# A four-layer kernel: local attention mixes its weights during the last gather, and attention with sinks takes its halves in another order

## Chip, cores and metric

One core of a Trainium2 chip runs the whole program once. The metric is the device time of one execution in microseconds, the median of three runs; the lower the better.

## What is computed

Twelve sublayers in a row work on a residual of 2 x 1024 tokens by 128 values, `x = x + f(layernorm(x))`, some with a factor 0.5. Three of them matter here.

```python
# the 8-expert layer (twice): x is normalised, the two best of 8 experts by the gate, gelu MLPs
w, idx = top_k(softmax(xn @ gate_w), 2); w = w / sum(w)
output = sum_e cw[e] * (gelu(xn @ w1[e] + b1[e]) @ w2[e] + b2[e]) + residual
# local attention: 16 heads of 64, blocks of 16 queries, a window of blocks, w_th mixes heads
attn = einsum('gh,bhnij->bgnij', w_th, softmax(sim)); out = attn @ v; return out @ w_out + b_out
# attention with sinks: 8 heads of 16, 4 key heads, window 128, the first 4 tokens always seen
allowed = (j <= i) & ((j < SINKS) | (j >= i - WINDOW + 1)); attn = softmax(where(allowed, scores, -inf))
```

## The kernel before

The residual stays in SBUF as 16 tiles of 128 tokens, four to a chunk of 512. Each sublayer is a class with one method for each engine (`tensor` for PE, `vector` for DVE, `scalar` for ACT, `gpsimd` for POOL). An engine runs the methods of a part's sublayers one after the other, in the order written by hand, and waits on semaphores for the others. So a wait also holds up all that is written behind it on that engine. There are four parts, with a barrier between them; the first holds `moe1`, `window`, `moe2` and `routed1`, the third `fp4_1`, `sinks` and `fp4_2`.

**The 8-expert layer** (`Moe`) sorts the tokens of each batch by expert, runs 23 slot tiles a batch through PE, stores the results to DRAM (L274 onwards in `sync`), and POOL gathers them back with 16 indirect DMAs a batch (`gather`, L277 to L283). DVE's `combine` (L570 to L578) multiplies each gathered row by its weight and adds it to the residual. Batch 0 is combined while batch 1's slots run; batch 1 (the last batch, 16 additions) only after its gather. `hand_over=True` leaves the last batch's gather to the next stage; before, only `moe2` has it.

**Local attention** (`Window`) first makes two sets of weights. `product` (L715 to L722; four calls) multiplies query by key weights a head, to `w_g`. `mix(c)` (L724 to L734; eight calls) needs DVE to multiply the output weights by the 16 head factors into `w_mix` (L999 to L1004, two buffers; call c waits until PE has used call c-2's) and PE to multiply them by the value weights, summed over the eight calls in banks 1 to 5; ACT copies the sums to `w_m` (L958 to L961), which only `project` needs, late in a round. The residual is normalised in four chunks (`normed`). Then 16 rounds g, of 64 queries by 2 each way, run: queries, scores (banks 1 to 4, the same as the sums of `mix`), mask, maximum, shift, exponential, sum, transposes, mean keys, projection. PE leads them.

**Attention with sinks** (`Sinks`) works in 16 rounds u, one tile of 128 tokens each. Two quads of four heads: the scores of quad 0 lie in banks 0 and 1, of quad 1 in banks 2 and 3. DVE's `masked(u, q)` (L2366 to L2379) evicts a quad with its mask and takes the maximum; ACT's `exps(u, q)` follows. A quad is divided by its sum on DVE in `normalised` (L2381 to L2392) or on POOL, for which DVE makes the inverse in `inverse` (L2394 to L2397) and POOL multiplies (L2060 to L2068). PE transposes the probabilities pair by pair (L2158 to L2168), ACT copies them out (`probs_T`, L2266 to L2270) with the next round's `exps(u + 1, 0)` between the second pair and the third, then copies the sinks (L2284), and only then may PE make `output(u - 1)` (L2196 to L2203). In some rounds a `slot` holds a piece of the projection of the next chunk, on PE and DVE; `NORM_AT` puts the normalisation of chunks 2 and 3 (L2316) into rounds 2 and 6.

Of the kernel before, what the change touches and what calls it, by code (L numbers as in the profile page):

```python
# [20 lines left out]
ALU = mybir.AluOpType  # L21
# [4 lines left out]
D = 128  # L26
# [156 lines left out]
class Moe:  # L183
# [101 lines left out]
    def take_over(self, pool, chain, summed):  # L285

        K, S, nc = self.K, self.S, self.K.nc
        b = BATCH - 1
        self.gather(pool, b)
        pool.wait_ge(self.gathered[b], 16 * 2 * M_TILES)  # L290
        pool.wait_ge(S.bias_added, CHUNKS)
        for half in range(2):
            x = K.x_chunk(2 * b + half)
            at = slice(half * CT, (half + 1) * CT)
            for k in range(2):
                pairs = K.m_pairs[:, b, k, at, :]
                chain(nc.gpsimd.tensor_tensor(pairs, pairs, spread(K.m_w[:, b, k, at], D), ALU.mult))
            for k in range(2):
                chain.settle()
                i = nc.gpsimd.tensor_tensor(x, x, K.m_pairs[:, b, k, at, :].rearrange("p t d -> p (t d)"), ALU.add)  # L300
                if k:
                    i.then_inc(summed, 1)
                else:
                    chain(i)

# [323 lines left out]
SUB = 128  # L629
# [11 lines left out]
class Window:  # L641
# [3 lines left out]
    def __init__(self, K, name):  # L645
        self.K, self.S = K, semaphores(K.sem, name, self.SEMS)

        uses = [("g", 0), ("g", 1), ("ln", 0), ("g", 2), ("g", 3)] + [("q", 0, j) for j in range(Q_USES)]
# [17 lines left out]
    def buffers(K):  # L666
        K.w_xT = K.scratch(BATCH * PADDED).rearrange("p (b n) -> p b n", b=BATCH)
# [3 lines left out]
        both = K.scratch(2 * WH * SUB)  # L671
        K.w_yT = both.rearrange("p (r h n) -> p r h n", r=2, h=WH)
        K.w_mix = both.rearrange("p (r h o) -> p r h o", r=2, h=WH)
# [3 lines left out]
        K.w_g = K.scratch(WH * D).rearrange("p (h d) -> p h d", h=WH)  # L677
        K.w_m = K.scratch((WH + 1) * D).rearrange("p (h d) -> p h d", h=WH + 1)
# [7 lines left out]
    def gpsimd(self, pool):  # L686
        loop(pool, CHUNKS, lambda k: ln_rstd(self.K, self.S, pool, k))
# [13 lines left out]
    def tensor(self, pe):  # L701
# [22 lines left out]
        def mix(c):  # L724

            if c == 0:
                pe.wait_ge(S.masked, 1)
# [8 lines left out]
        def scores(g, blocks):  # L736

            if blocks[0] == 0:
                if g:
                    pe.wait_ge(S.masked, g)  # L740
                pe.wait_ge(S.keys_ready, g + 1)
                pe.wait_ge(S.misc_used, self.misc["q", g, Q_USES - 1] + 1)
# [67 lines left out]
        normed(0)  # L810
        product(2)
        product(3)
        pe.wait_ge(S.zeroed, 1)
# [16 lines left out]
        queries(1, 2)  # L830
        queries(1, 3)
        pe.wait_ge(S.m_ready, 2)
# [39 lines left out]
    def scalar(self, act):  # L872
# [68 lines left out]
        product(0)  # L941
        product(1)
        normed(0)
        product(2)
        product(3)
        act.wait_ge(S.zeroed, 1)
        gather_keys(0)
        for j in range(Q_USES):
# [6 lines left out]
        queries(1, 0)  # L955
        queries(1, 1)
        exp(0)
        act.wait_ge(S.mix_used, CHUNKS_V)  # L958
        nc.scalar.activation(K.w_m[:, WH, :], K.bank[5][:, 0:D], ACT.Copy).then_inc(S.m_ready, 1)
        nc.scalar.activation(K.w_m[:, 0:WH, :].rearrange("p (n h) d -> p n (h d)", n=4),  # L960
                             K.psum[:, CHUNK:5 * CHUNK].rearrange("p (n x) -> p n x", n=4), ACT.Copy).then_inc(S.m_ready, 1)  # L961
        queries(1, 2)
        queries(1, 3)
# [26 lines left out]
    def vector(self, dve):  # L990
# [57 lines left out]
        mix(0)  # L1048
        mix(1)
        normed(1)  # L1050
        masked(0)
        normed(2)
        mix(2)
        normed(3)
        mix(3)
        largest(0)
        mix(4)
        shifted(0)
        mix(5)
        normalised(0)  # L1060
        mix(6)
        mix(7)
# [941 lines left out]
class Sinks:  # L2004
# [48 lines left out]
    def gpsimd(self, pool):  # L2053
# [6 lines left out]
        def normalised(u):  # L2060
            pool.wait_ge(S.inverted, u + 1)
            quad, r = slice(QUAD, 2 * QUAD), u % 2
            if u >= 2:
# [3 lines left out]
                .then_inc(self.probs_ready[1], 1)  # L2067
            nc.gpsimd.tensor_tensor(p, p, spread(K.s_inv[:, r, quad], S_WIN), ALU.mult).then_inc(self.probs_ready[1], 1)  # L2068
# [8 lines left out]
    def tensor(self, pe):  # L2077
# [78 lines left out]
        def transposes(u):  # L2156
            for g in range(S_PAIRS):
                pe.wait_ge(self.probs_ready[g // 2], (u + 1) * (1 + g // 2))  # L2158
# [138 lines left out]
    def vector(self, dve):  # L2297
# [58 lines left out]
        def sinks(u):  # L2356
            kind = min(u % S_TILES, 2)
            dve.wait_ge(S.sink_done, u + 1)
            if u >= 2:
                dve.wait_ge(self.probs_ready[0], u - 1)  # L2360
                dve.wait_ge(self.probs_ready[1], 2 * (u - 1))
# [19 lines left out]
        def normalised(u):  # L2381
            quad = slice(0, QUAD)
            dve.wait_ge(S.exp_done, 2 * u + 1)
# [4 lines left out]
            for h in range(QUAD):  # L2388
# [3 lines left out]
                .then_inc(self.probs_ready[0], 1)  # L2392

        def inverse(u):  # L2394
            quad = slice(QUAD, 2 * QUAD)
            dve.wait_ge(S.exp_done, 2 * u + 2)
# [26 lines left out]
        for u in range(TILES):  # L2423
            normalised(u)
            slot(u - 1, 2)
            inverse(u)
            if u in self.NORM_AT:
                normalise(self.NORM_AT[u])
            if u + 1 < TILES:
                masked(u + 1, 0)  # L2430
# [7 lines left out]
            if u + 1 < TILES:  # L2438
                masked(u + 1, 1)
# [728 lines left out]

def moe_routed(K, moe, routed):
# [8 lines left out]
    (lambda K: Moe(K, "moe1"), lambda K: Window(K, "window"), lambda K: moe_routed(K, "moe2", "routed1")),  # L3178
# [144 lines left out]
```

## Time and profile before

| what | us |
|---|---|
| median of three runs (2019.95 to 2023.99) | 2022.16 |
| the profiled execution's own time | 2022.84 |
| its span, first to last instruction | 2021.0 |
| PE busy in the span | 1621.0 (80%) |
| DVE busy | 1198.6 (59%) |
| ACT busy | 897.6 (44%) |
| POOL busy | 369.1 (18%) |

The page cuts the span into 40 slices of 50.5 us. PE's busy share reads 9 or 10 tenths in most, but 3 in the slice from 152 us and 6 to 8 in those from 1061 to 1364 us; the granted clock is low in the same slices. The first is the change from the 8-expert layer to local attention, the second is attention with sinks. A time in a row counts from the span's start; a row of the timeline gives start, length, engine, line, operation, what it writes and reads, how many instructions were merged (one matmul of 32-bit data makes two), and in brackets how long the engine was idle before it and what ended that.

### The profile page before, as it was taken

The page shows a single profiled execution, that of the slowest core. Times are in us where ns is not written, and L with a number is a line of the kernel's source. Part 1 is how long each engine was busy: PE and PEld are TensorE (multiplying, and loading weights), DVE is VectorE, ACT ScalarE, POOL GpSimd, SP SyncE. Part 2 cuts the span into 40 slices and gives each one's busy share as a digit, 9 for nine tenths or more (in the row PEclk, how much of TensorE's full clock was granted, in tenths as well). Part 3 has the DMA queues.
Part 4 walks back from the last instruction along what each step waited for, and adds up shares of the span by engine and source line. Part 5 has one row for each costly group of instructions (what it writes and reads, how often), then busy time and mean ns, then how long its engine had stood idle before and what let it go on. Part 6 is the DMA issues. An engine that isn't in the chain of part 4 may idle for free. (4 is left out here: it accounts for less than half of the span.)

```text
span 2021.0 us, 28229 instructions
## 1 busy us (share of the span) xinstructions
PE 1621.0 (80%) x9467; PEld 1031.3 (51%) x9467; DVE 1198.6 (59%) x2598; ACT 897.6 (44%) x2027; POOL 369.1 (18%) x399
## 2 busy tenths in 40 slices
PE   3993899999499897599466878866674989999967
PEld 2893588887399564366344555544441222222224
DVE  6343465554634667775975554459457777878713
ACT  1671244442167335132323444543321777878852
POOL 4333000000423500000221110112120122222220
PEclk9996999999589899699676666558776899999988
DMA  9311000000031100000000000000004131110000
GB/s 363 107 53 30 1 1 1 1 1 1 21 103 53 30 1 1 0 1 1 0 0 1 1 1 1 1 1 1 1 16 126 41 79 42 41 41 2 2 1 21
DMA packets 47127, 60.01 MB, mean 30 GB/s; under 512 B 4688, under 2 KB 41616, under 8 KB 44688
## 3 DMA queue, kind: packets, MB, share of 16 engines
q1 hardware_dynamic: 42896, 49.87, 8.4%
q0 software_dynamic: 4096, 8.40, 1.4%
q8 instruction: 78, 1.28, 0.3%
q14 instruction: 57, 0.47, 0.1%
HBM read 34.33 MB, written 17.63 MB: 26 GB/s over the span
## 5 line engine op out<-in xcount | busy, mean ns | idle before, releaser
L3035 DVE TENSOR_REDUCE scratch<-psum 128x1 f32<-128x1024 f32 x256 | 300.6, 1219 | 84.5 <-PE psum L2858 84.5
L2995 ACT ACTIVATE scratch<-psum 128x512 f32<-128x512 f32 x512 | 273.0, 600 | 66.6 <-PE psum L2886 65.6
L2886 PE MATMUL psum<-w_moe,scratch 75*128 75x512 bf16 x512 | 164.3, 393 | 13.2 <-DMA w_moe<-dense_max 9.5
L2899 PE MATMUL psum<-scratch 128*32 128x512 f32 x1024 | 139.0, 615 | 0.7 <-ACT scratch L2995 0.7
L2886 PEld LDWEIGHTS psum<-w_moe,scratch 75*128 75x128 bf16 x512 | 39.8, 97 | 185.6 <-ACT scratch L2995 128.2
L452 ACT ACTIVATE scratch<-psum,w_moe 128x128 f32<-128x128 f32 x368 | 105.1, 368 | 41.6 <-PE psum L377 41.4
L2857 PE MATMUL psum<-scratch,w_moe 64*128 64x512 bf16 x256 | 91.6, 412 | 24.9 <-DVE scratch L3035 13.0
L883 ACT ACTIVATE scratch<-psum 128x512 f32<-128x512 f32 (+1 forms) x88 | 50.6, 595 | 136.5 <-PE psum L789 83.3
L1042 DVE COPY scratch<-psum 128x512 f32<-128x512 f32 x64 | 44.0, 687 | 104.4 <-PE psum L769 104.3
L377 PE MATMUL psum<-scratch 128*128 128x128 f32 x736 | 101.6, 282 | 2.5 <-DVE scratch L599 1.6
L1262 ACT ACTIVATE scratch<-psum 128x512 f32<-128x512 f32 x72 | 43.0, 597 | 133.7 <-PE psum L1196 133.6
L393 PE MATMUL psum<-w_moe,scratch 128*128 x736 | 98.8, 276 | 3.6 <-ACT scratch L452 3.0
L2263 ACT ACTIVATE scratch<-scratch 128x260 f32<-128x260 f32 x128 | 63.7, 500 | 83.9 <-DVE scratch L2379 83.9
L377 PEld LDWEIGHTS psum<-scratch 128*128 128x128 f32 x736 | 92.6, 198 | 4.5 <-DVE scratch L599 4.0
L1214 PEld LDWEIGHTS psum<-w_routed,scratch 128*128 128x128 f32 x576 | 75.4, 191 | 33.3 <-issue 27.3
L393 PEld LDWEIGHTS psum<-w_moe,scratch 128*128 128x128 f32 x736 | 89.5, 191 | 5.4 <-issue 4.9
L2790 POOL TENSOR_TENSOR scratch<-normed,scratch 128x16 f32<-128x16 f32 x16 | 46.5, 2906 | 239.7 <-ACT normed L2987 239.7
L282 POOL DMA_INDIRECT scratch<-moe_out,scratch x64 | 61.5, 961 | 125.0 <-DMA moe_out<-scratch 106.5
L1195 PE MATMUL psum<-scratch,w_routed 128*128 128x512 f32 x144 | 76.1, 610 | 3.0 <-DVE scratch L1357 1.6
L789 PEld LDWEIGHTS psum<-scratch 128*128 128x128 f32 x512 | 67.2, 197 | 20.4 <-issue 10.3
L1214 PE MATMUL psum<-w_routed,scratch 128*128 128x128 f32 x576 | 76.1, 275 | 0.3
L1196 PE MATMUL psum<-scratch,w_routed 128*128 128x512 f32 x144 | 75.3, 605 | 0.0
(371 smaller groups left out, 3392.3 us busy)
## 6 DMA issues: line engine op xcount, KB each, us to landing
moe_out<-scratch SPq DMA_DIRECT2D x8, 512.0 KB, 3.3
dense_parts<-scratch SPq DMA_DIRECT2D x8, 384.0 KB, 3.5
w_moe<-dense_parts SPq DMA_DIRECT2D x16, 192.0 KB
scratch<-dense_parts SPq DMA_DIRECT2D x16, 192.0 KB
moe_slots<-residual SPq DMA_DIRECT2D x2, 1472.0 KB, 15.3
w_window<-in_window SPq DMA_DIRECT2D x1, 2372.5 KB, 14.8
w_routed<-in_routed SPq DMA_DIRECT2D x1, 2248.0 KB, 19.8
w_moe<-in_moe SPq DMA_DIRECT2D x1, 2133.0 KB, 9.2
```

The lines of the kernel that those rows point to most:

```text
L377: i = nc.tensor.matmul(K.bank[3 + n % 2][:, h * P:(h + 1) * P], K.m_expert[:, n % 2, h * P:(h + 1) * P], K.m_slot_T[:, n % 2, :], start=Tr ...
L393: i = nc.tensor.matmul(K.bank[5 + n % 2][:, 0:D], K.m_hidden[:, n % 2, h * P:(h + 1) * P], w2[:, bass.ds(e * (HC * D) + h * D, D)], start= ...
L452: i = nc.scalar.activation(K.m_hidden[:, n % 2, h * P:(h + 1) * P], K.bank[3 + n % 2][:, h * P:(h + 1) * P], ACT.Gelu, bias=K.w.moe_b1[:, ...
L789: i = nc.tensor.matmul(bank[:, n * SUB:(n + 1) * SUB], K.w_g[:, 4 * j + n, :], K.w_xT[:, batch, at:at + SUB], start=True, stop=True)
L1195: nc.tensor.matmul(K.bank[2 + n % 2], wg, K.r_xT[:, c, :], start=True, stop=True)
L1196: nc.tensor.matmul(K.bank[4 + n % 2], wu, K.r_xT[:, c, :], start=True, stop=True).then_inc(S.gate_up_done, 1)
L1214: i = nc.tensor.matmul(out_bank[c % 2][:, t * P:(t + 1) * P], K.r_hidden[:, n % 2, t * P:(t + 1) * P], w, start=(j == 0 and t == 0), stop= ...
L2857: nc.tensor.matmul(bank, K.e_query[0:E_TILE, n, h, q:q + P], K.e_key[0:E_TILE, n, h, 0:CHUNK], start=True, stop=True)
L2886: nc.tensor.matmul(K.bank[4 + e % 3], K.e_key[rows, n, h, kt * P:(kt + 1) * P], K.e_query[rows, n, h, half * CHUNK:(half + 1) * CHUNK], st ...
L2899: m = nc.tensor.matmul(K.bank[7][32 * h:32 * h + 32, :], K.e_quad[:, q % 2, kt, h, :], K.e_prob[:, g % 2, h, :], start=(kt == 0), stop=(kt ...
L2995: nc.scalar.activation(K.e_prob[:, g % 2, h, :], K.bank[4 + (QUAD * g + h) % 3], ACT.Exp, scale=E_D ** -0.5)\
L3035: nc.vector.tensor_reduce(K.e_max[:, w % 2, column:column + 1], K.psum[:, 2 * (at % 2) * CHUNK:2 * (at % 2 + 1) * CHUNK], AXX, ALU.max, ne ...
```

## The change

It makes `moe1` hand over its last batch, and moves work in `Window` and `Sinks`.

```diff
+    def combine_last(self, dve, ch):
+        dve.wait_ge(self.gathered[b], 16 * 2 * M_TILES)
+        for k in range(2):
+            for t in range(M_TILES):
+                ch(nc.vector.scalar_tensor_tensor(out=x, in0=K.m_pairs[:, b, k, t, :], scalar=K.m_w[:, b, k, t:t + 1], in1=x,
+            ch.settle()
...
     def buffers(K):
+        both = K.scratch(2 * WH * SUB)
+        K.w_g = K.scratch(WH * D).rearrange("p (h d) -> p h d", h=WH)
+        K.w_m = K.scratch((WH + 1) * D).rearrange("p (h d) -> p h d", h=WH + 1)
...
     def gpsimd(self, pool):
+        self.moe.gather(pool, BATCH - 1)
         loop(pool, CHUNKS, lambda k: ln_rstd(self.K, self.S, pool, k))
...
         def mix(c):
-            if c == 0:
-                pe.wait_ge(S.masked, 1)
...
         product(0)
         product(1)
-        normed(0)
+        mix(0)
         product(2)
         product(3)
+        for c in range(1, CHUNKS_V):
+            mix(c)
+        normed(0)
...
         scores(0, range(GB))
         normed(1)
-        mix(0)
         normed(2)
-        mix(1)
         keys_T(0)
-        mix(2)
         normed(3)
-        mix(3)
-        queries(1, 0)
-        mix(4)
-        queries(1, 1)
-        for c in range(5, CHUNKS_V):
-            mix(c)
-        queries(1, 2)
-        queries(1, 3)
-        pe.wait_ge(S.m_ready, 2)
+        for j in range(Q_USES):
+            queries(1, j)
...
+        for c in range(CHUNKS_V):
+            mix(c)
+        self.moe.combine_last(dve, ch)
         normed(0)
...
         normed(1)
+        normed(2)
         masked(0)
-        normed(2)
-        mix(2)
+        largest(0)
+        shifted(0)
         normed(3)
...
         def normalised(u):
-            quad, r = slice(QUAD, 2 * QUAD), u % 2
+            quad, r = slice(0, QUAD), u % 2
...
         for u in range(TILES):
+            inverse(u)
+            if u + 1 < TILES:
+                masked(u + 1, 0)
             normalised(u)
             slot(u - 1, 2)
-            inverse(u)
             if u in self.NORM_AT:
                 normalise(self.NORM_AT[u])
             if u + 1 < TILES:
-                masked(u + 1, 0)
+                masked(u + 1, 1)
             slot(u, 0)
...
             if u + 2 < TILES:
                 sinks(u + 2)
-            if u + 1 < TILES:
-                masked(u + 1, 1)
             slot(u, 1)
```

The new places in the scratch memory keep `w_mix`, `w_g` and `w_m` off the gathered rows. ACT's copies of the sums of `mix` now stand before its first `normed`, and `scores(0)` waits for them. In `Sinks` the quads change places: POOL now divides quad 0 and DVE quad 1, and the waits of PE and DVE follow.

DVE, from the last slot tile of `moe1` into `Window`, before (in `after` lines below L306 have moved by 1 to 13; L610 is the slot's copy, L577 the combine, L126 to L150 the normalisation, L1003 `mix`):

```order
L610 COPY scratch<-psum 128x128
L577 SCALAR_TENSOR_TENSOR residual<-scratch,residual 128x128 x16
L126 BN_STATS ln_stats<-residual 128x6 x4
L130 BN_AGGR ln_moments<-ln_stats 128x2 x4
L132 TENSOR_SCALAR ln_var_eps<-ln_moments 128x4
L150 TENSOR_SCALAR normed<-residual,ln_moments,ln_rstd 128x128 x4
L1046 MEMSET scratch 128x2x31
L1047 MEMSET scratch 128x2
L1003 TENSOR_TENSOR scratch<-w_window 128x2048 x2
L126 BN_STATS ln_stats<-residual 128x6 x4
L130 BN_AGGR ln_moments<-ln_stats 128x2 x4
L132 TENSOR_SCALAR ln_var_eps<-ln_moments 128x4
```

and now (L622 the slot's copy, L1005 `mix`, L314 `combine_last`):

```order
L622 COPY scratch<-psum 128x128
L1005 TENSOR_TENSOR scratch<-w_window 128x2048 x8
L314 SCALAR_TENSOR_TENSOR residual<-scratch,residual 128x128 x16
L126 BN_STATS ln_stats<-residual 128x6 x4
L130 BN_AGGR ln_moments<-ln_stats 128x2 x4
L132 TENSOR_SCALAR ln_var_eps<-ln_moments 128x4
L150 TENSOR_SCALAR normed<-residual,ln_moments,ln_rstd 128x128 x4
L1051 MEMSET scratch 128x2x31
L1052 MEMSET scratch 128x2
```

The eight multiplications of `mix` stand ahead of the combine, not behind it.

PE at the same place, before (L720 `product`, L711 the transposes of `normed`, L789 queries, L745 scores, L730 and L732 `mix`):

```order
L393 MATMUL psum<-w_moe,scratch 128x128
L720 MATMUL psum<-w_window 128x128 x8
L711 MATMUL psum<-w_const,normed 128x128 x4
L720 MATMUL psum<-w_window 128x128 x8
L789 MATMUL psum<-scratch 128x128 x16
L745 MATMUL psum<-scratch 128x65 x16
L711 MATMUL psum<-w_const,normed 128x128 x4
L730 MATMUL psum<-scratch,w_window 128x512 x4
L732 MATMUL psum<-w_window 128x128
```

and now (L733 `product`, L741 and L743 `mix`, seven of the eight calls after the second `product`):

```order
L405 MATMUL psum<-w_moe,scratch 128x128
L733 MATMUL psum<-w_window 128x128 x8
L741 MATMUL psum<-scratch,w_window 128x512 x4
L743 MATMUL psum<-w_window 128x128
L733 MATMUL psum<-w_window 128x128 x8
L741 MATMUL psum<-scratch,w_window 128x512 x4
L743 MATMUL psum<-w_window 128x128
```

All of `mix` comes ahead of the first transposes.

DVE in round u = 1 of attention with sinks, before (L2329 to L2334 a rotation in a slot, L2384 to L2391 `normalised`, L2397 `inverse`, L2372 to L2379 `masked`, L2402 the update, L2362 the sinks):

```order
L2329 TENSOR_TENSOR scratch<-psum,w_sinks 128x512
L2384 RECIPROCAL scratch<-scratch 128x4
L2390 TENSOR_SCALAR scratch<-scratch 128x256 x4
L2391 TENSOR_TENSOR scratch<-scratch 128x16
L2331 TENSOR_TENSOR scratch<-psum,w_sinks 128x512
L2334 TENSOR_TENSOR scratch<-scratch 128x512
L2397 RECIPROCAL scratch<-scratch 128x4
L2372 TENSOR_TENSOR scratch<-psum,w_sinks 128x2x256 x2
L2377 TENSOR_REDUCE scratch<-scratch 128x4
L2379 TENSOR_SCALAR scratch<-scratch 128x4
L2329 TENSOR_TENSOR scratch<-psum,w_sinks 128x512
L2402 TENSOR_TENSOR residual<-psum,residual 128x128
```

and now (L2394 `inverse`, L2369 to L2376 `masked`, L2381 to L2388 `normalised`, L2328 and L2331 the rotation):

```order
L2394 RECIPROCAL scratch<-scratch 128x4
L2369 TENSOR_TENSOR scratch<-psum,w_sinks 128x2x256 x2
L2374 TENSOR_REDUCE scratch<-scratch 128x4
L2376 TENSOR_SCALAR scratch<-scratch 128x4
L2381 RECIPROCAL scratch<-scratch 128x4
L2387 TENSOR_SCALAR scratch<-scratch 128x256 x4
L2388 TENSOR_TENSOR scratch<-scratch 128x16
L2328 TENSOR_TENSOR scratch<-psum,w_sinks 128x512
L2331 TENSOR_TENSOR scratch<-scratch 128x512
L2369 TENSOR_TENSOR scratch<-psum,w_sinks 128x2x256 x2
L2374 TENSOR_REDUCE scratch<-scratch 128x4
L2376 TENSOR_SCALAR scratch<-scratch 128x4
```

The inverse and the eviction of quad 0 come ahead of the rotation, which waits for PE, and the eviction of quad 1 comes at the round's end no longer.

## Rows read from the trace of the kernel before

**Rows 1.** POOL and DVE: start, length (us), line, out<-in, [idle before <-releaser], 175 to 190 us

```profile
177.44 0.94 POOL L282 DMA_INDIRECT scratch<-moe_out,scratch  x1 [0.30 <-issue]
...
179.97 5.29 DVE L577 SCALAR_TENSOR_TENSOR residual<-scratch,residual 128x128 f32<-128x128 f32 x16 [24.51 <-DMA scratch<-moe_out,scratch]
...
188.17 1.12 DVE L150 TENSOR_SCALAR normed<-residual,ln_moments,ln_rstd 128x128 f32<-128x128 f32 x4 [1.17 <-POOL ln_rstd L141]
```

**Rows 2.** PE in order of time, from 155 to 262 us

```profile
155.06 1.71 PE L720 MATMUL psum<-w_window 64*128 64x128 f32 x16
...
193.47 5.93 PE L789 MATMUL psum<-scratch 128*128 128x128 f32 x32
...
200.18 3.76 PE L745 MATMUL psum<-scratch 128*128 128x65 f32 x32 [0.78 <-ACT scratch L883]
...
209.58 3.60 PE L730 MATMUL psum<-scratch,w_window 128*128 128x512 f32 x8
...
235.13 5.40 PE L730 MATMUL psum<-scratch,w_window 128*128 128x512 f32 x8 [4.45 <-DVE scratch L1003]
...
246.54 0.65 PE L758 MATMUL psum<-w_const,scratch 128*65 128x128 f32 x4 [0.35 <-ACT scratch L960]
```

**Rows 3.** DVE in order of time, 205 to 235 us, and its first closing addition

```profile
209.23 2.29 DVE L1003 TENSOR_TENSOR scratch<-w_window 128x2048 f32<-128x2048 f32 x1 [0.26 <-PE psum L732]
...
230.08 1.24 DVE L1031 TENSOR_REDUCE scratch<-scratch 128x16 f32<-128x1040 f32 x1 [5.90 <-ACT scratch L918]
...
231.64 1.24 DVE L1035 TENSOR_TENSOR scratch<-scratch 128x1040 f32<-128x1040 f32 x1
...
504.37 1.88 DVE L1079 TENSOR_TENSOR residual<-residual,psum 128x512 f32<-128x512 f32 x3 [4.66 <-PE psum L805]
```

**Rows 4.** ACT in order of time, 185 to 230 us

```profile
190.56 0.60 ACT L883 ACTIVATE scratch<-psum 128x512 f32<-128x512 f32 x1 [4.12 <-PE psum L711]
...
227.68 1.28 ACT L918 ACT_TABLE_LOAD   x1
```

**Rows 5.** Stretches from 193 and 235 us: length, PE, PEld, DVE, ACT, POOL busy, granted clock, DMA

```profile
193.00:197.00 4.00, 4.00 (x19) 3.78 (x19) 2.69 (x13) 1.84 (x6) 1.01 (x1) 0.50 0.00 0
...
235.00:239.00 4.00, 3.87 (x5) 1.65 (x6) 2.28 (x2) 0.00 (x0) 0.00 (x0) 0.57 0.00 0
```

**Rows 6.** Waits of the attention with sinks: total us, times, longest us

```profile
PE psum L2168 <- POOL scratch L2068: 8.8, 5, 2.8
...
PEld psum L2140 <- DVE scratch L2372: 8.6, 15, 2.0
```

**Rows 7.** PE in order of time in that stage, four of its sixteen rounds

```profile
1105.01 1.45 PE L2168 MATMUL psum<-w_const,scratch 128*128 128x128 f32 x8
...
1108.96 1.74 PE L2168 MATMUL psum<-w_const,scratch 128*128 128x128 f32 x8 [2.50 <-POOL scratch L2068]
...
1112.86 0.68 PE L2203 MATMUL psum<-w_sinks,scratch 128*128 128x128 f32 x4 [0.24 <-ACT scratch L2284]
...
1194.73 3.62 PE L2168 MATMUL psum<-w_const,scratch 128*128 128x128 f32 x16
...
1202.88 1.19 PE L2203 MATMUL psum<-w_sinks,scratch 128*128 128x128 f32 x4 [4.42 <-ACT scratch L2284]
...
1307.33 3.64 PE L2168 MATMUL psum<-w_const,scratch 128*128 128x128 f32 x16
...
1313.16 0.68 PE L2203 MATMUL psum<-w_sinks,scratch 128*128 128x128 f32 x4 [2.08 <-ACT scratch L2284]
...
1327.18 0.72 PE L2203 MATMUL psum<-w_sinks,scratch 128*128 128x128 f32 x4 [2.26 <-ACT scratch L2284]
...
1335.51 1.97 PE L2168 MATMUL psum<-w_const,scratch 128*128 128x128 f32 x8 [1.17 <-POOL scratch L2068]
```

**Rows 8.** DVE and POOL in order of time in that stage, line 2316 twice

```profile
1074.37 1.11 DVE L2316 TENSOR_SCALAR normed<-residual,scratch 128x128 f32<-128x128 f32 x4
...
1107.01 1.89 POOL L2068 TENSOR_TENSOR scratch<-scratch 128x1024 f32<-128x1024 f32 x1
...
1194.11 2.66 DVE L2316 TENSOR_SCALAR normed<-residual,scratch 128x128 f32<-128x128 f32 x4
```

**Rows 9.** Line 282, the gathers: ns min/median/max, first and last start

```profile
L282 POOL DMA_INDIRECT scratch<-moe_out,scratch x64: 940/945/1299, 112.9 to 680.5; - x64
```

More of the change, by code:

```diff
@@ L643, with __init__ @@
                       " exp_done soft_ready probs_T_done probs_T_ready y_done y_ready out_done final_done final_used")
-    def __init__(self, K, name):
-        self.K, self.S = K, semaphores(K.sem, name, self.SEMS)
-        uses = [("g", 0), ("g", 1), ("ln", 0), ("g", 2), ("g", 3)] + [("q", 0, j) for j in range(Q_USES)]
+    def __init__(self, K, name, moe):
+        self.K, self.S, self.moe = K, semaphores(K.sem, name, self.SEMS), moe
+        uses = [("g", 0), ("g", 1), ("g", 2), ("g", 3), ("ln", 0)] + [("q", 0, j) for j in range(Q_USES)]
         uses += [("ln", 1), ("ln", 2), ("keys", 0), ("ln", 3)] + [("q", 1, j) for j in range(Q_USES)]
@@ L666, in buffers @@
     def buffers(K):
+        both = K.scratch(2 * WH * SUB)
+        K.w_yT = both.rearrange("p (r h n) -> p r h n", r=2, h=WH)
+        K.w_mix = both.rearrange("p (r h o) -> p r h o", r=2, h=WH)
+        K.w_g = K.scratch(WH * D).rearrange("p (h d) -> p h d", h=WH)
+        K.w_m = K.scratch((WH + 1) * D).rearrange("p (h d) -> p h d", h=WH + 1)
         K.w_xT = K.scratch(BATCH * PADDED).rearrange("p (b n) -> p b n", b=BATCH)
@@ L939, in project @@
             evacuate(u, K.w_outT[:, g // STEPS, at:at + SUB], bank(u)[:, 0:SUB], bias=K.w.w_bias)
-        product(0)
-        product(1)
+        for j in range(4):
+            product(j)
+        act.wait_ge(S.mix_used, CHUNKS_V)
+        nc.scalar.activation(K.w_m[:, WH, :], K.bank[5][:, 0:D], ACT.Copy).then_inc(S.m_ready, 1)
+        nc.scalar.activation(K.w_m[:, 0:WH, :].rearrange("p (n h) d -> p n (h d)", n=4),
+                             K.psum[:, CHUNK:5 * CHUNK].rearrange("p (n x) -> p n x", n=4), ACT.Copy).then_inc(S.m_ready, 1)
         normed(0)
-        product(2)
-        product(3)
         act.wait_ge(S.zeroed, 1)
@@ L954, in scalar @@
         normed(3)
-        queries(1, 0)
-        queries(1, 1)
         exp(0)
[L958 to L963, printed above, removed]
+        for j in range(Q_USES):
+            queries(1, j)
         for g in range(GROUPS_N):
@@ L2381, in normalised @@
         def normalised(u):
-            quad = slice(0, QUAD)
-            dve.wait_ge(S.exp_done, 2 * u + 1)
+            quad = slice(QUAD, 2 * QUAD)
+            dve.wait_ge(S.exp_done, 2 * u + 2)
             ch(nc.vector.reciprocal(K.s_inv[:, u % 2, quad], K.s_sum[:, u % 2, quad]))
@@ L2387, in normalised @@
                 dve.wait_ge(S.sinks_T_done, u - 1)
-            for h in range(QUAD):
+            for h in range(QUAD, 2 * QUAD):
                 p = K.s_prob[:, u % 2, h, 0:S_WIN]
```

41 lines of the change are left out of this document (18 added, 23 removed).

## The prediction

> **What bounds the kernel now.** I read the 40 slices of the page first. PE is full in most of them and thin in two places, and the change touches both. There I read the timeline of each engine, the waits, and last the windows for the granted clock.
>
> *The gap before local attention.* DVE's combine starts at 179.97 after an idle time of 24.51, so DVE has had nothing to do since 155.46, until the last gathered row landed. The combine takes 5.29 and ends at 185.26; the normalised tiles follow 4.03 later, at 189.29 [rows 1]. PE's `product` needs no tokens and runs at 155.06, its queries only at 193.47 [rows 2]. In between PE waits for nothing but this chain. All eight calls of `mix` come behind it, between the first scores and the loop: PE needs 3.60 for one call and DVE 2.29 [rows 2, 3], and the last ones even make PE wait for DVE, 4.45 before 235.13. The loop of 16 rounds starts at 246.54 [rows 2]; from there to the first closing addition at 504.37 [rows 3] a round takes (504.37 - 246.54) / 16 = 16.1.
>
> *Attention with sinks.* A steady round takes 14.0 (1327.18 - 1313.16), and from the first transposes to `output` 5.83 (1313.16 - 1307.33) [rows 7]. Two kinds of round are worse. In three of them (u = 1, 4, 8) the second pair of transposes waits for POOL, as 2.50 at 1108.96; POOL's 1.89 [rows 8] starts late because its inverse stands on DVE behind a rotation that waits for PE. From transposes to `output` it is 7.85 there (1112.86 - 1105.01). In rounds 2 and 6, where the normalisation of a chunk stands ahead of `masked(u + 1, 0)`, it is 8.15 (1202.88 - 1194.73), and `output` waits 4.42 for ACT [rows 7]. POOL's tardiness costs PE 8.8 in five waits [rows 6].
>
> **Part one: `mix` in the gap.** DVE starts at 155.46 instead of idling, and its first call is done near 157.8. PE makes one call in 3.7 (3.60 and a small product of 0.1, an estimate). From 157.9 eight calls and the second `product` of 1.7 [rows 2] need 8 x 3.7 + 1.7 = 31.3, which is more than the gap: PE is done at 189.2. DVE's two buffers tie its last call to the end of PE's sixth, 157.9 + 6 x 3.7 + 1.7 = 181.8, so DVE is free only at 184.1. The gather has landed by 179.97, so the combine now starts 4.1 late and ends at 189.4. This is the price of the edit, since the combine is queued behind `mix` on DVE, and all of PE waits for the combine.
>
> From there the chain, step by step with rows of before:
> - normalised at 189.4 + 4.03 = 193.4 (ACT's five copies of the sums end before that, with some 4 us of room).
> - ACT's copy of the transposes, +1.87 (191.16 against 189.29) [rows 1, 4]: 195.3.
> - queries up to scores, +6.7 (200.18 - 193.47): 202.0; scores +3.76 [rows 2]: 205.8.
> - DVE's `normed(2)` is now ahead of the first mask, behind PE's transposes of `normed(1)` (0.65, as the row at 246.54; 1.12 for DVE) [rows 1, 2]: 207.6.
> - mask, maximum, shift, three passes over 128 x 1040 at some 1.2 [rows 3]: 211.1; they no longer stand between calls of `mix`.
> - `normed(3)`, 4.03 at most, and its copy, 1.87: 217.0.
> - ACT's table and exponential until DVE's sum, 230.08 - 227.68 = 2.40 [rows 3, 4]: 219.4; sum and division until 232.88, 2.8 [rows 3]: 222.2.
>
> So the loop starts near 222.3 and not at 246.54: 24.2 earlier. It then starts on a PE that has been waiting. Behind the idle 4.45 at 235.13 the granted clock was 0.57 for the next 4 us [rows 5], and that call took 5.40 in place of 3.60: 1.8 is lost [rows 2]. Before, the loop came behind PE at work; I take the same 1.8 for its cold start. The queries ran at 0.50 before [rows 5], and they come behind an idle time of some 4 us still, so I leave them as they are. Gain 24.2 - 1.8, say **22**. Bounds: the cold start between 0 and 4 (twice the row), the steps behind the scores 4 too long or too short: 14 to 26. The gathers beside `mix` are free in this sum: 16 of them start 1.24 apart (0.94 and 0.30 of idle [rows 1]), and over both layers the median is 945 ns, the longest 1299 [rows 9].
>
> A row speaks against that last step. DVE's four normalisations take 2.66 at 1194.11, but 1.11 alone at 1074.37 [rows 8]; POOL's multiplication of two SBUF tiles is running beside the slow one. DVE and POOL can hold each other up, and `mix` and the gathers now share 26 us. The Trainium skill, page "SBUF — State Buffer", section "Who interferes with whom", says that a DVE instruction with two SBUF inputs, as `mix` is, contends with a GpSimd instruction that reads SBUF, under an exclusive lock; it also infers that descriptor generation, which writes, is not starved by that. By the first sentence rival B below would come true, by the second my sum. No row here shows a gather beside a product of two SBUF tiles, so I keep both.
>
> **Part two: the halves of attention with sinks.** The inverse and `masked(u + 1, 0)` now come ahead of the rotation and of the normalisation, so POOL and ACT get theirs at the round's start.
> - Rounds 1, 4 and 8 become steady from transposes to `output`: 3 x (7.85 - 5.83) = 6.0.
> - Rounds 2 and 6: 2 x (8.15 - 5.83) = 4.6. I take 3.2, since POOL now has the quad that PE transposes first and multiplies it in 1.89 [rows 8] where DVE, to judge by its 1.11 for four tiles half as wide [rows 8], would need less; I put 0.7 a round on that, an estimate.
> - The last round's wait for POOL, 1.17 at 1335.51 [rows 7]: 1.2.
> - PE's weight loads of the scores wait 8.6 in 15 rounds for the eviction of quad 1 [rows 6], which is now earlier; since the same chain (transposes, copies, exponentials, copies, sinks, `output`, update, scores) goes round whoever is first, I take 1.5.
> - In the first round POOL is later than DVE was: -1.0.
>
> Together 10.9, say **11**. Bounds: 0, if the chain over PE and ACT takes all of it back; 19, if the 8.6 and the 4.6 come whole.
>
> **The sum.** 22 + 11 = 33. The profiled execution took 2022.84; 2022.84 - 33 = 1989.8. The median of the runs lies 0.7 below that execution: I predict 1989.5, about 1.6% faster.
>
> **Rivals.**
> - *B, gathers wait for `mix`.* If a gather can't run while DVE multiplies, one fits before 161.6, three fit while PE makes its second `product` and the second call, and one into each gap of 1.4 (3.7 - 2.3) of the last four calls: 8 by 184.1. The other eight start 1.24 apart, the last at 192.8, and it lands 2.5 later, as 179.97 - 177.44 [rows 1]. Combine at 195.3 in place of 184.1: 11.2 worse, 2000.7. For it: the row of 2.66; against it: a gather reads a short list of indices and nothing more. 15%.
> - *C, the order of the halves brings nothing.* ACT's work of a round is the same, and `output` waits for ACT in steady rounds too (2.08 and 2.26 [rows 7]). What POOL's wait gives up, ACT's takes. 2022.84 - 22 - 0.7 = 2000.1. 13%.
> - *D, shorter chains everywhere.* 19 in the second part and 26 in the first: 2022.84 - 45 - 0.7 = 1977.1. 8%.
> - *E, the other side.* Before, eight calls of `mix` stood close ahead of the loop, and PE came into it at full clock. Now it starts behind a chain of waits, at half. If it stayed at the lower level, a PE-led round of 16.1 would lose as the row at 235.13 does, 5.40 / 3.60, which is up to 8 a round. From the fifth round on (5 x 8 = 40) this eats the 33; at six rounds it is 15 slower than before, 2037. Against it: the lower clock of 235 to 239 lasted for one call. 3%.
>
> **How the numbers follow.** Forecast 61%, B 15%, C 13%, D 8%, E 3%. The forecast's own bounds (14 to 26, and 0 to 19) mostly lie within 1978 to 2000, D at their lower end and B and C at 2000 to 2001; with the 2 of play in those sums the range is 1976 to 2003. B and C together (2011) and E lie outside. A change of 0.2%, 4 us, is about what a measurement of this kernel can tell from none. Faster by more than that in all but E and a part of the unforeseen: 0.95; the same 0.02; slower 0.03.
>
> **What would show it.** In the profile after: eight DVE products of 2.3 from 155.5 to 184, gathers still 945 ns and 1.24 apart, the combine at 184 and ending near 189.4, the loop's first transposes near 222, and a clock back at full within its first round. In attention with sinks no wait of PE for POOL above 1 us in rounds 1, 4 and 8, the four normalisations near 1.1, and the three rounds about 2 shorter. Wrong would be: gathers stretched or thinned out between the products (B), waits of `output` for ACT that grew by what POOL's lost (C), or rounds of local attention over 16.1 (E).

## The result and the profile after

The changed kernel takes 1947.14 us (median of three runs, 1943.57 to 1950.43) against 2022.16: a ratio of 0.963, 95% interval 0.960 to 0.966. That is 75 less, where 33 was forecast, and below the low end of the range, 1976. The direction and both places were right, one of the two sizes was not.

| what | before | after |
|---|---|---|
| profiled execution's own time, us | 2022.84 | 1950.43 |
| start of local attention's loop | 246.54 | 226.97 |
| first closing addition of local attention | 504.37 | 484.69 |
| first `output` of attention with sinks | 1112.86 | 1084.83 |
| last `output` of attention with sinks | 1344.14 | 1268.77 |
| PE busy in the whole span | 1621.0 | 1573.6 |

So local attention gives 19.6 to 19.7, and attention with sinks 55.7 more (75.4 at its last `output`): 8.4 ahead of its first `output`, 47.3 from there to the last. 3.0 is given back in the stages behind it.

**The gap.** DVE in order of time (start, length, line; the brackets give the idle time before it), answering to [rows 1, 3]:

```profile
155.71 4.48 DVE L1005 TENSOR_TENSOR scratch<-w_window 128x2048 f32<-128x2048 f32 x2
...
171.15 2.29 DVE L1005 TENSOR_TENSOR scratch<-w_window 128x2048 f32<-128x2048 f32 x1 [1.36 <-PE psum L743]
...
182.12 2.29 DVE L1005 TENSOR_TENSOR scratch<-w_window 128x2048 f32<-128x2048 f32 x1 [1.36 <-PE psum L743]
...
189.26 4.41 DVE L314 SCALAR_TENSOR_TENSOR residual<-scratch,residual 128x128 f32<-128x128 f32 x16 [4.85 <-DMA scratch<-moe_out,scratch]
...
484.69 1.88 DVE L1076 TENSOR_TENSOR residual<-residual,psum 128x512 f32<-128x512 f32 x3 [4.36 <-PE psum L818]
```

DVE is free at 184.41, as forecast (184.1), and then idles 4.85 for the last gathered row. The gathers on POOL, beside [rows 9]:

```profile
166.66 0.94 POOL L282 DMA_INDIRECT scratch<-moe_out,scratch  x1 [0.30 <-issue]
167.91 2.70 POOL L282 DMA_INDIRECT scratch<-moe_out,scratch  x1 [0.30 <-issue]
170.91 0.94 POOL L282 DMA_INDIRECT scratch<-moe_out,scratch  x1 [0.30 <-issue]
172.16 2.10 POOL L282 DMA_INDIRECT scratch<-moe_out,scratch  x1 [0.30 <-issue]
...
186.79 0.94 POOL L282 DMA_INDIRECT scratch<-moe_out,scratch  x1 [0.30 <-issue]
```

Seven of the 16 take 1.98 to 2.70 instead of 0.94; each of them begins while a product runs. Together they are 9.1 longer, and the last of the 16 starts at 186.79 in place of 177.44 [rows 1]. The product of 171.15 ends at 173.44, and the gather of 172.16 ends 0.8 after it. But the gather of 170.91, which began 0.24 ahead of that product, took 0.94; three more like it did too. PE in order of time, beside [rows 2]:

```profile
189.01 0.38 PE L743 MATMUL psum<-w_window 128*128 128x128 f32 x2
197.74 1.09 PE L724 MATMUL psum<-w_const,normed 128*128 128x128 f32 x4 [8.35 <-DVE normed L150]
199.72 6.42 PE L802 MATMUL psum<-scratch 128*128 128x128 f32 x32 [0.89 <-ACT scratch L889]
...
226.97 0.60 PE L771 MATMUL psum<-w_const,scratch 128*65 128x128 f32 x4
```

PE's mixing ends at 189.4, as forecast (189.2). The whole loop in one window, after and (second fence) before; columns as in [rows 5]:

```profile
226.97:484.69 257.72, 252.26 (x1864) 218.53 (x1863) 136.84 (x154) 104.04 (x209) 0.00 (x0) 0.99 0.00 1
```

```profile
246.54:504.37 257.83, 252.28 (x1862) 218.84 (x1863) 136.86 (x154) 104.37 (x210) 0.00 (x0) 0.99 0.01 1
```

The loop costs the same, 257.7 and 257.8, at a clock of 0.99: no cold start was paid, and rival E is out. PE had been at work just before, from 219.94, on queries at a clock of 0.59.

**Attention with sinks.** First to last `output`, after and before:

```profile
1084.83:1268.77 183.94, 143.00 (x1130) 99.38 (x1130) 112.76 (x276) 98.73 (x315) 30.88 (x30) 0.75 0.00 1
```

```profile
1112.86:1344.14 231.28, 186.75 (x1130) 125.13 (x1131) 115.87 (x278) 100.71 (x315) 31.14 (x30) 0.63 0.00 1
```

PE is busy for 43.8 less with the same 1130 matmuls, and the time in which it does nothing goes only from 44.5 to 40.9. The gain of 47.3 stands in the profile as a higher clock, 0.75 for 0.63, not as shorter waits. Two rounds without a slot in the changed kernel, the second fence a steady round of before:

```profile
1193.72:1203.13 9.41, 6.13 (x76) 4.78 (x76) 6.89 (x16) 6.85 (x23) 2.07 (x2) 1.00 0.01 2
1228.10:1240.90 12.80, 10.44 (x75) 7.78 (x76) 7.17 (x17) 6.63 (x23) 2.07 (x2) 0.60 0.01 2
```

```profile
1299.13:1313.16 14.03, 11.36 (x76) 8.25 (x76) 7.16 (x17) 6.74 (x22) 2.07 (x2) 0.64 0.00 0
```

The same round takes 9.4 at the higher level of the clock and 12.8 at a mean of 0.60. Among the waits, one that I had left out of my rows is gone; before, then after (total, times, longest):

```profile
ACT scratch L2263 <- DVE scratch L2379: 83.9, 23, 5.5
```

```profile
PE psum L2165 <- POOL scratch L2065: 6.6, 4, 3.0
...
ACT scratch L2260 <- DVE scratch L2376: 4.7, 3, 3.6
```

ACT's exponentials waited 83.9 for DVE's maxima and now wait 4.7. In a steady round of before the update, the eviction of quad 1 right behind it, and the exponentials that wait 5.03 for its maximum are these rows:

```profile
1313.88 0.29 DVE L2402 TENSOR_TENSOR residual<-psum,residual 128x128 f32<-128x128 f32 x1 [4.83 <-PE psum L2203]
...
1315.18 1.28 DVE L2372 TENSOR_TENSOR scratch<-psum,w_sinks 128x512 f32<-128x512 f32 x2
...
1318.04 0.51 ACT L2263 ACTIVATE scratch<-scratch 128x260 f32<-128x260 f32 x1 [5.03 <-DVE scratch L2379]
```

PE's waits for POOL went only from 8.8 [rows 6] to 6.6, one of them 3.00 (in round 2).

### The profile page after: what moved, and what is told of

The parts are those of the page before. It is cut to its first block and busy times, and to the rows that moved or that the text cites. A ratio compares the mean times of both kernels' runs of the same rounds, so it can differ in the third digit from the quotient of the medians.

```text
span 1948.6 us, 28226 instructions
## 1 busy us (share of the span) xinstructions
PE 1573.6 (81%) x9467; PEld 1004.2 (52%) x9467; DVE 1195.1 (61%) x2598; ACT 895.3 (46%) x2027; POOL 377.7 (19%) x399
## 5 line engine op out<-in xcount | busy, mean ns | idle before, releaser
L389 PE MATMUL psum<-scratch 128*128 128x128 f32 x736 | 101.6, 283 | 2.4 <-DVE scratch L611 1.5
L282 POOL DMA_INDIRECT scratch<-moe_out,scratch x64 | 70.5, 1102 | 125.5 <-DMA moe_out<-scratch 107.1
L1211 PEld LDWEIGHTS psum<-w_routed,scratch 128*128 128x128 f32 x576 | 75.4, 192 | 33.3 <-issue 27.3
L802 PE MATMUL psum<-scratch 128*128 128x128 f32 x512 | 72.4, 290 | 1.0 <-ACT scratch L889 0.9
```

What stands on the lines that cost most here:

```text
L389: i = nc.tensor.matmul(K.bank[3 + n % 2][:, h * P:(h + 1) * P], K.m_expert[:, n % 2, h * P:(h + 1) * P], K.m_slot_T[:, n % 2, :], start=Tr ...
L802: i = nc.tensor.matmul(bank[:, n * SUB:(n + 1) * SUB], K.w_g[:, 4 * j + n, :], K.w_xT[:, batch, at:at + SUB], start=True, stop=True)
L1211: i = nc.tensor.matmul(out_bank[c % 2][:, t * P:(t + 1) * P], K.r_hidden[:, n % 2, t * P:(t + 1) * P], w, start=(j == 0 and t == 0), stop= ...
```

## Experiments

Theories at the start: in local attention, DVE's products stretch the gathers. In attention with sinks there is a *ring* that the change opens: `output`, update, sinks, eviction of quad 1, its exponentials, the inverse, POOL, transposes, `output`. Its rivals: POOL's early inverse and the quads' change of places (what my prediction costed), and the clock.

**The two halves.**

```diff
 window_half, against the changed kernel: class Sinks as before, so in its vector
         for u in range(TILES):
-            inverse(u)
-            if u + 1 < TILES:
-                masked(u + 1, 0)
             normalised(u)
             slot(u - 1, 2)
+            inverse(u)
...
 sinks_half, against the changed kernel: all but class Sinks as before, so
-    (lambda K: moe_window(K, "moe1", "window"), lambda K: moe_routed(K, "moe2", "routed1")),
+    (lambda K: Moe(K, "moe1"), lambda K: Window(K, "window"), lambda K: moe_routed(K, "moe2", "routed1")),
...
```

> Only the first half of the change: the weights of local attention are mixed during the gather, attention with sinks is as before. The trace of the changed kernel has the loop of local attention start at 226.97 in place of 246.54, and the marks behind it stay 20 ahead up to attention with sinks. Theory (the two halves add, and this one gives 20): 2002, and no change in the rounds of attention with sinks. Rival (an earlier start or another memory plan also shifts the later stages): under 1990 or over 2012.

> Only the second half: attention with sinks in its new order, all else as before. Theory (the halves add): 53 to 55 less than before, 1967 to 1970, with the stage's first to last output 184 as in the changed kernel, not 231. Rival (a part of the gain needs the first half): over 1980. My prediction for this half was 11, that is 2011.

Measured beside the kernel before (2024.08): `window_half` 2003.99, ratio 0.990 (0.989 to 0.992), its 15 rounds of attention with sinks 231.4 long as before. `sinks_half` 1964.31, ratio 0.971 (0.969 to 0.972), 177.2 from first to last `output`. So 20 and 60; they add to 80 where the whole change gave 75, and in `sinks_half` the stage is 6.7 shorter at a higher clock (mean 0.81 against 0.75) with the same instructions.

**What in the second half.**

```diff
 early_only, against the kernel before
             if u + 1 < TILES:
                 masked(u + 1, 0)
+                masked(u + 1, 1)
             slot(u, 0)
...
                 sinks(u + 2)
-            if u + 1 < TILES:
-                masked(u + 1, 1)
 late_second, against sinks_half
-            if u + 1 < TILES:
-                masked(u + 1, 1)
             slot(u, 0)
...
                 sinks(u + 2)
+            if u + 1 < TILES:
+                masked(u + 1, 1)
```

> The kernel before with one thing moved: DVE evicts quad 1 of the next tile right behind quad 0, ahead of the update, not behind the sinks; the quads keep their engines, the inverse and quad 0 stay behind the normalisation. Theory (a ring: output, update, sinks, eviction of quad 1, its exponentials, the inverse, POOL, the second pairs' transposes, output; the early eviction opens it): most of the 55, so 1967 to 1987. Rival (what counts is that POOL gets its inverse early and the quads change places): under 15, so 2007 or more.

> The second half of the change without that one thing: POOL has quad 0 and its inverse comes first, quad 0 is evicted ahead of the normalisation, but quad 1 is evicted behind the update and the sinks as before. Theory (the ring): under 15 gained, 2007 or more, and ACT's exponentials of quad 1 still wait for DVE. Rival (POOL's early inverse and the change of places): 35 to 55 gained, 1967 to 1987.

`early_only` 1985.91, ratio 0.981 (0.980 to 0.983): 38 gained by one moved call. `late_second` 2012.30, ratio 0.994 (0.992 to 0.996): 12 gained by all the rest, nearly the 11 that I had given to the whole. Steady rounds are 14.0 with the late eviction and 12.8 to 13.0 with the early one, both at a clock near 0.6; `early_only` also has one of 9.5 at 1.00. 38 and 12 make 50, not 60: the rest comes only with both, or with the clock. ACT's wait for the maxima is 20.8 in `early_only` and 69.6 in `late_second`, against 83.9.

**The clock.** Idle transposes in rounds 10 to 14 keep PE busier; nothing reads what they write, so this adds work and changes no output.

```diff
 before_filled (4), after_filled (4): ahead of output; ..._more: 10 there and 4 behind output
+            if 10 <= u < 15:
...
+                for n in range(4):
+                    nc.tensor.transpose(K.bank[6][:, n % 4 * P:(n % 4 + 1) * P], K.w.ident, K.w.ident)
             if u:
                 output(u - 1)
```

> The kernel before with four transposes of the identity into the idle bank 6, ahead of the output, in rounds 10 to 14 of attention with sinks; nothing reads them, and the order of everything else stays. Those five rounds take 14.0 each at a granted clock of 0.63 (the last of them 11.2). Theory (what keeps the steady rounds at the lower clock is PE's waiting, and a good part of the gain of the change is clock): the clock of these rounds goes up to 0.8 or more and a round to 10 to 12, so 10 to 15 less in all, 2007 to 2014. Rival (the clock only follows, the ring sets the round): the rounds stay at 14.0 or grow by the 1 to 2 of the added work, 2022 to 2030.

> The changed kernel with the same four transposes in rounds 10 to 14. It has rounds of 9.4 where the granted clock is 1.00, and of 12.0 to 13.0 where it is 0.60. Theory (clock): rounds 10 to 14 go to 9.4 to 10.5, 8 to 14 less in all, 1933 to 1939. Rival (the clock follows): no gain, or 1 slower a round, 1947 to 1953.

Four were too few. In `before_filled` the five rounds stayed at 0.63 and 13.8; 2023.76, ratio 1.000 (0.999 to 1.001). `after_filled` had 9.5 at 1.00 in the first of them and 12.2 to 13.3 at 0.60 to 0.72 in the others; its times ran from 1927.36 to 1948.79, so its median, 1936.15, says nothing of the filling.

> The kernel before with 14 transposes a round into the idle bank 6 in rounds 10 to 14: ten ahead of the output, four behind it. Four of them had not moved the clock (0.63) nor the round (14.0 to 13.8). Theory A (the ring sets the round, and PE at the lower clock is only part of it): if the clock stays at 0.6 the rounds grow to 14 to 16. Theory B (a PE kept busy is given the higher clock, and the ring shortens with it): the clock of these rounds goes to 0.9 or more and a round to 10 to 12, so 10 to 20 less in all.

> The same 14 transposes a round in the changed kernel. Theory A: clock 0.6 as it was in these rounds, 13 to 15 a round, the kernel 0 to 10 slower than the unaltered one beside it. Theory B: clock 0.9 or more, rounds of 9.4 to 11, the kernel 5 to 15 faster.

> The changed kernel itself, unaltered, beside the other three on one chip: 1944 to 1950 as measured, or spread wider. The rounds of attention with sinks without a slot took 9.4 at a granted clock of 1.00 and 12.0 to 13.0 at 0.60 to 0.72 in its first profile. Theory (the same program finds the higher clock in other rounds from execution to execution): the stage differs by some us from the 183.9 of the first profile, with a different row of clocks. Rival (the row of clocks belongs to the program): 183.9 again.

Fourteen moved the clock. A filled round in `before_filled_more`, then in `after_filled_more`:

```profile
1284.90:1297.90 13.00, 10.09 (x90) 7.79 (x89) 7.16 (x17) 6.52 (x22) 2.07 (x2) 0.87 0.01 2
```

```profile
1210.70:1220.10 9.40, 7.65 (x89) 6.26 (x90) 7.15 (x18) 6.63 (x22) 2.07 (x2) 1.00 0.01 3
```

In the order of before three of the five rounds got a clock of 0.87 to 0.89, and took 13.1 for 14.0; the other two stayed at 0.63 (13.9 and 14.5). The kernel takes 2021.90, ratio 0.9985 (0.9975 to 0.9995). In the changed order all filled rounds take 9.4 at 1.00; 1932.35, ratio 0.955 (0.953 to 0.957), beside 1943.35, 0.960 (0.958 to 0.962), of the unaltered one on the same chip. Neither theory was wholly right: the ring sets the round of the kernel before, the clock that of the changed one. `after_again` also had another row of clocks than the first profile, and 177.8 for its 183.9: the same program meets the higher level in other rounds.

**Which part closes the ring.** The same filling in `late_second` and in `early_only`.

> The kernel of the run late_second (the new order and the quads' new places, but quad 1 evicted behind the update) with the 14 idle transposes in rounds 10 to 14, which raised the clock of these rounds to 0.87 in the kernel before and to 1.00 in the changed one. Theory (the late eviction alone closes the ring): 13.1 a round as in the kernel before with the same filling. Rival (the ring was closed by POOL's late inverse or the place of the quads, and the late eviction only adds to it): 9.4 to 11.

> The kernel of the run early_only (the order of before, with the early eviction of quad 1 alone) with the same filling. Theory (the early eviction alone opens the ring): 9.4 to 9.6 a round at a clock of 1.00 in rounds 10 to 14. Rival: 11 or more.

A filled round of `late_filled`, then of `early_filled`:

```profile
1269.40:1281.20 11.80, 8.60 (x89) 6.53 (x89) 7.04 (x17) 6.52 (x22) 2.07 (x2) 1.00 0.01 2
```

```profile
1243.60:1253.00 9.40, 7.68 (x89) 6.25 (x90) 7.05 (x17) 6.51 (x23) 2.07 (x2) 1.00 0.01 3
```

The kernels took 2000.86 and 1960.80, one execution each. With the early eviction alone a filled round is 9.4, as with the whole change. With all but it four of the five take 11.9 at the same clock (the first took 13.9 at 0.63), between the two expectations of `late_filled`. So the late eviction costs 2.5 of a round at full clock by itself. What lies between 11.9 and the 13.1 of before, POOL's turn, the order of the quads or the clock (0.87), is not parted. The ring in order of time in `late_filled`:

```profile
1269.36 0.68 PE L2203 MATMUL psum<-w_sinks,scratch 128*128 128x128 f32 x4 [0.80 <-ACT scratch L2292]
...
1270.08 0.29 DVE L2410 TENSOR_TENSOR residual<-psum,residual 128x128 f32<-128x128 f32 x1 [3.87 <-PE psum L2203]
...
1271.16 1.28 DVE L2380 TENSOR_TENSOR scratch<-psum,w_sinks 128x512 f32<-128x512 f32 x2
1272.54 1.24 DVE L2385 TENSOR_REDUCE scratch<-scratch 128x4 f32<-128x1040 f32 x1
...
1274.01 0.51 ACT L2271 ACTIVATE scratch<-scratch 128x260 f32<-128x260 f32 x1 [4.79 <-DVE scratch L2387]
...
1276.88 1.14 DVE L2398 TENSOR_SCALAR scratch<-scratch 128x256 f32<-128x256 f32 x4
...
1278.17 1.09 PE L2168 MATMUL psum<-w_const,scratch 128*128 128x128 f32 x8 [0.81 <-DVE scratch L2399]
...
1279.90 1.07 ACT L2278 ACTIVATE scratch<-psum 128x512 f32<-128x512 f32 x2
1280.86 0.25 ACT L2292 ACTIVATE scratch<-psum 32x128 f32<-32x128 f32 x1
...
1281.25 0.68 PE L2203 MATMUL psum<-w_sinks,scratch 128*128 128x128 f32 x4 [0.79 <-ACT scratch L2292]
```

`output` releases the update (1270.08); behind it on DVE stand the eviction of quad 1 (1271.16) and its maximum; ACT waits 4.79 for that and then makes the exponentials of quad 1; DVE divides the quad (1276.88), PE transposes it, ACT copies it and the sinks, and the next `output` starts 11.89 after the last. With the early eviction, the step from update to eviction is cut.

**The gathers.**

```diff
 one_tile_mix: DVE's product of a call
-            nc.vector.tensor_tensor(K.w_mix[:, c % 2], K.w.w_out[:, c, :].unsqueeze(1).broadcast_to([P, WH, D]),
-                                    K.w.w_th[:, c, :].unsqueeze(2).broadcast_to([P, WH, D]), ALU.mult).then_inc(S.mix_ready, 1)
+            for h in range(WH):
+                m = nc.vector.tensor_scalar(K.w_mix[:, c % 2, h, :], K.w.w_out[:, c, :], K.w.w_th[:, c, h:h + 1], None, ALU.mult)
 act_mix: DVE makes calls 0, 1, 2, 4 and 6; ACT makes 3, 5 and 7, for h in range(WH):
+                i = nc.scalar.activation(K.w_mix[:, c % 2, h, :], K.w.w_out[:, c, :], ACT.Copy, scale=K.w.w_th[:, c, h:h + 1])
 split_mix: both forms, heads 0 to DVE_HEADS[c] on DVE, the rest on ACT
+DVE_HEADS = (12, 10, 9, 9, 9, 9, 7, 5)
```

> The changed kernel with each product of mix (two SBUF tiles, 128x2048, 2.29) written as 16 products of one tile by a number per partition (128x128 each, like the four normalisations of 1.11, so some 0.28 each and 4.5 a call). In the changed kernel the gathers beside a product take 2.1 to 2.7, the others 0.94, and the combine starts at 189.26. Theory (it is the second SBUF tile that holds up a gather): all 16 gathers 0.95 again, the last starting near 178, though DVE, now at 4.5 a call, is itself done only near 192 and the kernel 2 to 5 slower. Rival (any work of DVE holds up a gather): gathers of over 2 remain.

One execution, 1939.11, so not the 2 to 5 slower that the theory had. POOL and DVE:

```profile
168.41 1.06 POOL L282 DMA_INDIRECT scratch<-moe_out,scratch  x1 [0.30 <-issue]
...
179.99 1.01 POOL L282 DMA_INDIRECT scratch<-moe_out,scratch  x1 [0.30 <-issue]
```

```profile
171.91 3.26 DVE L1006 TENSOR_SCALAR scratch<-w_window 128x128 f32<-128x128 f32 x16 [2.26 <-PE psum L743]
```

All 16 gathers take 0.94 to 1.07 while DVE is busier than in the changed kernel. That does not show that the second SBUF tile holds them, as the theory has it: the edit also cut each instruction of 2.29 into 16 of 0.20, and a gather that waits only for the end of the instruction it meets can't take over 2 behind one of 0.20. Other rows speak for the length. Six of these gathers, of 0.97 to 1.07, end 0.81 to 0.82 after a one-tile product that ran when they began, as the long ones in the changed kernel end 0.8 after theirs. And in the trace of before a cast of one SBUF tile held a gather; an operation on one SBUF tile and a PSUM bank did not:

```profile
662.46 0.62 DVE L1377 CAST scratch<-w_routed 96x1024 bf16<-96x1024 f32 x1
662.62 1.30 POOL L282 DMA_INDIRECT scratch<-moe_out,scratch  x1 [0.30 <-issue]
```

```profile
675.31 0.69 DVE L1360 TENSOR_TENSOR scratch<-scratch,psum 128x512 f32<-128x512 f32 x1 [0.27 <-ACT scratch L1262]
675.47 0.95 POOL L282 DMA_INDIRECT scratch<-moe_out,scratch  x1 [0.30 <-issue]
```

The first gather ends 0.84 after the cast; it is the 1299 of [rows 9]. By these rows a gather waits for the end of such an instruction that runs when it begins, and the short ones kept that wait small. Whether a second tile adds to it is open.

A product is 0.20, not the 0.28 I had estimated. DVE, at 3.2 a call, is done only at 189.7, and the loop starts at 226.24, against 226.97 in the changed kernel, though this execution came out of the 8-expert layer 1.8 later.

> The changed kernel with three of the eight calls of mix (3, 5 and 7) multiplied by ACT, 16 products of 128x128 by a number per partition each; ACT idles there. Theory (the combine at 189.26 is late by the gathers that DVE's products stretch, some 5, and DVE's last product): three stretches fewer, the gather lands near 184 to 186, the combine starts then and the kernel is 3 to 5 faster, 1942 to 1944. Rival (PE waits for ACT's slower products, some 4.5 a call, and its eighth call ends later than 190): no gain, 1946 to 1951.

Ratio 0.956 (0.954 to 0.958), 1936.97, 5 below the expected 1942 to 1944 (single executions of the unaltered kernel ranged from 1939.79 to 1950.43). The combine starts at 185.62. PE waits some 1.2 for ACT three times (ACT takes 4.78 a call), but its eighth call still ends 0.6 before it needs the first normalised tiles. The loop starts 6.0 earlier:

```profile
185.62 4.41 DVE L314 SCALAR_TENSOR_TENSOR residual<-scratch,residual 128x128 f32<-128x128 f32 x16 [3.73 <-DMA scratch<-moe_out,scratch]
```

```profile
196.32 3.87 PE L805 MATMUL psum<-scratch 128*128 128x128 f32 x32 [1.59 <-ACT scratch L892]
...
220.98 0.65 PE L774 MATMUL psum<-w_const,scratch 128*65 128x128 f32 x4
```

The combine gives 3.6 of these 6.0. Another 2.5 come from PE's queries, which the theory had not counted: 3.87 at a clock of 1.00 after an idle time of 0.61 ahead of the first transposes, against 6.42 at 0.58 after 8.35 in the changed kernel.

> The changed kernel with each call of mix shared by heads between DVE (12 to 5 heads, one tile by a number per partition, some 0.2 each) and ACT (the rest, 0.3 each). Theory (what kept local attention 5 behind my sum is the gathers stretched by DVE's second SBUF tile; with the one-tile form and a shared load neither a gather nor PE waits): gathers of 0.95 to 1.07, landed by 182, the combine at 183 to 184, PE's eighth call done at 189 to 190, the loop's first transposes at 218 to 220 against 226.97, so 7 to 9 below the changed kernel. Rival (the stage was already held by PE's 31 of mixing and the copies of the sums): 223 or later, 0 to 4 below it.

1935.79, ratio 0.955 (0.952 to 0.958), but the loop started at 224.78, not at 218 to 220. The gathers were 0.94 to 1.02 and had landed, but the combine started at 187.41, since PE had to wait for its first call:

```profile
160.68 5.37 PE L745 MATMUL psum<-scratch,w_window 128*128 128x512 f32 x8 [1.95 <-ACT scratch L955]
```

ACT's share of call 0 stood behind its copies of `product`; PE waited 1.95 and then ran its first call at the lower clock, 5.37 for 3.70, and that execution came out of the 8-expert layer 1.6 later; DVE's last share of `mix` follows PE's sixth call. In its profile attention with sinks took 172.3, against 177.8 in `after_again`: much of its lower time is the clock.

**Both together**: `act_mix` with the 14 idle transposes.

> The changed kernel with two things that each made it faster: three calls of mix on ACT (6 off the start of local attention's loop) and the 14 idle transposes in rounds 10 to 14 of attention with sinks (11 less beside the unaltered one). Theory (stages behind one another add up): 1943 - 6 - 11, so 1924 to 1928. Rival (the clock pays back elsewhere what it gave): 1931 or more.

1927.96 (1924.07 to 1929.55), ratio 0.952 (0.950 to 0.954): the two add up, and this version beats both kernels.

## Why the prediction was wrong, and where it was right

- *`mix` in the gap*: right in the chain and near in its worth, 19.6 at the loop's start and 20 alone, for 22 (14 to 26). Inside, errors of opposite sign. I let the gathers go free beside `mix`; they cost 5.2 (189.26 for 184.1). But the cold start of 1.8 was not paid, as the clock stood at 1.00 in the loop's first 4 us, and the combine took 4.41, not 5.29. So a part of the agreement is luck. Rival B was half true: a gather that begins while a product runs waits for it, but one that began 0.24 ahead did not, and more fit in than that rival reckoned: 13 were done by 184.1, not 8. The 1299 of [rows 9], a gather behind a one-tile cast, was such a wait already. The Trainium skill's rule that I weighed ("SBUF — State Buffer", "Who interferes with whom") holds in its first sentence; its inference that such a product leaves descriptor generation alone did not save these gathers.
- *Halves of attention with sinks*: wrong. The step that failed is the one on the 8.6 of PE's weight loads, "since the same chain (transposes, copies, exponentials, copies, sinks, `output`, update, scores) goes round whoever is first, I take 1.5". The chain is not the same: before, the eviction of quad 1 stood on DVE behind the update, and so in the ring; now it does not. Where I put 1.5, that eviction alone gained 38 (and 48 on top of all the rest, 60 less 12). The wait that shows it, ACT's 83.9 for DVE's maxima, was in the view of waits and not in my rows. My upper bound of 19 summed waits of PE; but most of the gain came as shorter matmuls.
- The other terms of that half (three rounds with a rotation, the two normalisations, the last round) came to 9.4 in my sum, and `late_second`, which leaves out the failed step, gained 12. Their mechanism was partly other than I wrote: PE no longer waits for POOL in rounds 1, 4 and 8, but 3.00 in round 2, and 2.52 in the first, for which I had put 1.0. The normalisation of line 2313 is back at 1.12.
- *The clock* I treated as given within attention with sinks. It set how much the order was worth: at 0.6 the opened ring saves 1.2 of a round (12.8 for 14.0), while at 1.00 the round is 9.4, and the order of before can use a higher clock only in part (13.1 at 0.87). In which rounds an execution gets the higher clock no step of mine could tell; the stage took 183.9 and 177.8 in two executions of the same kernel.
- Rival C (0 from this half) had ACT's waiting as its argument, and looked at the wait of `output` for the sinks' copy, not at the one in front of the exponentials. Rival D named a larger gain, 1977, but had no mechanism that could reach 1947.
- Two slips that change nothing above: 1989.8 less 0.7 is 1989.1, not 1989.5; and PE's busy share reads 9 tenths in 18 of the 40 slices, not in most, with other thin ones (4 tenths from 505, 960 and 1516 us) that the change does not touch.

## What to carry to other kernels

Write out each ring through the engines' queues with the order of every engine in it: an instruction that stands behind a wait is in the ring, even if its data were ready a round ago. Moving it ahead of the wait was one call here, and gained 38. Where PE's granted clock lies between its levels, a saved wait may come back as shorter matmuls, so bound the gain by PE's busy time at the full clock too, not by its waits alone. Give DVE work beside indirect gathers the form of short instructions, or move it to another engine.

## What was not expected of the hardware

- A gather of 0.94 that began while a DVE product of two SBUF tiles ran (2.29) took 1.98 to 2.70 and ended 0.8 after it. Beside the same product in 16 one-tile pieces of 0.20 the gathers took 0.94 to 1.07. A one-tile cast of 0.62 held a gather too (1.30).
- The same round of the same kernel ran at 1.00 and at 0.60, 9.4 and 12.8 us, without any difference in its instructions, and from execution to execution in other rounds. Fourteen idle transposes a round held it at 1.00, four didn't. The Trainium skill, "TensorE: Matmul & The Clock Gate", section "A second HAM failure mode: psum-queue depth-cycling", tells of a clock that swings between its two levels where PE pauses often and shortly; the rows agree (waits of 0.6 to 2.3 each round). What makes one round start at the higher level and another not stays open.
